# A decoder layer on eight cores: the rotation's cosine product is kept in its PSUM bank

## The edit

The cosine product is written back to the PSUM bank that it reads, and the addition takes it from there and writes `k_rot` or `q_rot`. A bank that held K or Q is now released by that addition (`rope_done`), where the cosine product released it before. The wait for the scores of an earlier step goes from the cosine product to the addition. In the turns, VectorE does the addition of Q0 ahead of the second maxima, and that of Q1 ahead of the transposes' low part and the fourth maxima; the second X and V units and a transpose with scores 2 and 3 trade places on TensorE, and ScalarE and VectorE take those units in the same order. The order of the other steps is unchanged: on VectorE the addition of K still comes right behind the cosine product of Q0.

```diff
+                def bank_free(u):
+
+                    if u < 2:
+                        return
+                    before = unit_at[u - 2]
+                    if before[0] in "KQ":
+                        pe.wait_ge(rope_done, turned_no(before) + 1)
+                    else:
+                        pe.wait_ge(proj_free, plain_no[before] + 1)
...
-                    wait(pe, proj_free, u - 1)
+                    bank_free(u)
...
                     values(turn - 2, 0)
+                    transposes(turn - 1, 0)
+                    if turn >= 1:
+                        scores(turn, 2)
+                    if turn >= 1:
+                        scores(turn, 3)
                     if turn >= 3:
                         value(turn + 1, 1)
                     if turn >= 2:
                         normed(turn + 2, 1)
-                    transposes(turn - 1, 0)
-                    if turn >= 1:
-                        scores(turn, 2)
-                    if turn >= 1:
-                        scores(turn, 3)
                     key(turn + 2)
...
-                        wait(dve, score_full, 4 * (which - 1))
                         if kind == "K":
-                            nc.vector.tensor_tensor(k_rot[:, which % 2, :], bank[:, 0:T], cos_sb[:],
-                                                    ALU.mult).then_inc(proj_free, 1)
+                            nc.vector.tensor_tensor(bank[:, 0:T], bank[:, 0:T], cos_sb[:],
+                                                    ALU.mult).then_inc(times_cos, 1)
                         else:
...
+                            both = bank.rearrange("p (a n) -> p a n", a=2)
+                            nc.vector.tensor_tensor(both, both, cos_sb[:].unsqueeze(1).to_broadcast([P, 2, T]),
+                                                    ALU.mult).then_inc(times_cos, 1)
...
-                    dve.wait_ge(proj_free, unit_no[unit] + 1)
-                    dve.wait_ge(rope_sin, 3 * which + j + 1)
+                    bank = proj_ps[:, unit_no[unit] % 2, :]
+                    dve.wait_ge(times_cos, turned_no(unit) + 1)
+                    dve.wait_ge(rope_sin, turned_no(unit) + 1)
+
+                    wait(dve, score_full, 4 * (which - 1))
                     if kind == "K":
-                        dst, add = k_rot[:, which % 2, :], swap[:, 0, 0:T]
+                        dst, one, two = k_rot[:, which % 2, :], bank[:, 0:T], swap[:, 0, 0:T]
                     else:
                         dst = q_rot[:, :, which % 2, 2 * t:2 * t + 2, :].rearrange("p b a n -> p a b n")
-                        add = swap[:, j, :].rearrange("p (a b n) -> p a b n", a=2, b=TPB)
-                    nc.vector.tensor_tensor(dst, dst, add, ALU.add).then_inc(rope_done, 1)
+                        one, two = (x.rearrange("p (a b n) -> p a b n", a=2, b=TPB) for x in (bank, swap[:, j, :]))
+                    nc.vector.tensor_tensor(dst, one, two, ALU.add).then_inc(rope_done, 1)
...
                     if turn >= 1:
                         query(turn + 1, 1)
+                    if turn >= 1:
+                        rotate_query(turn + 1, 0)
...
                     if turn >= 1:
                         maxima(turn, 2)
+                    if turn >= 1:
+                        rotate_query(turn + 1, 1)
                     pt_half(turn - 1, 0)
                     if turn >= 1:
                         key_low(turn + 1)
+                    if turn >= 1:
+                        maxima(turn, 3)
```

More of the change, by code:

```diff
@@ L102, in bass_decoder_layer, with turned_no @@
     act_no = {u: n for n, u in enumerate([u for u in projection_units() if u[0] != "A"])}
+    plain_no = {u: n for n, u in enumerate([u for u in projection_units() if u[0] not in "KQ"])}
+    unit_at = projection_units()
+    def turned_no(unit):
+        kind, which, t = unit
+        return 3 * which + (0 if kind == "K" else 1 + t)
     PROJ = ["wk", "wq0", "wv", "wq1", "wq2", "wq3"]
@@ L285, in bass_decoder_layer @@
         proj_free = sem("proj_free")
+        times_cos = sem("times_cos")
         rope_sin = sem("rope_sin")
@@ L468, in proj @@
                     name = {"K": "wk", "V": "wv"}.get(kind, f"wq{which % HK}")
-                    pe.wait_ge(proj_free, unit_no[("X", b, TPB - 1)] + 1)
+                    pe.wait_ge(proj_free, plain_no[("X", b, TPB - 1)] + 1)
                     pe.wait_ge(weight_lo, split_no[name] + 1)
@@ L523, in values @@
                     pe.wait_ge(pt_lo_done, 3 * s + (1 if blk == 0 else 3))
-                    pe.wait_ge(proj_free, unit_no[("V", b, TPB - 1)] + 1)
+                    pe.wait_ge(proj_free, plain_no[("V", b, TPB - 1)] + 1)
                     wait(pe, o_lo_done, 2 * s + blk)
@@ L613, in _ @@
                         scores(turn, 1)
+                    if turn + 1 == CTX_AFTER:
+                        ctx_spread()
                     if turn >= 2:
@@ L621, in _ @@
                     values(turn - 2, 0)
[L622 to L625, removed]
                     transposes(turn - 1, 0)
@@ L630, in _ @@
                         scores(turn, 3)
+                    if turn >= 3:
+                        value(turn + 1, 1)
+                    if turn >= 2:
+                        normed(turn + 2, 1)
                     key(turn + 2)
@@ L636, in _ @@
                     query(turn + 2, 1)
-                    if turn + 2 == CTX_AFTER:
-                        ctx_spread()
                 pe.wait_ge(rows_ready, 1)
@@ L840, in _ @@
                         exps(turn, 0)
-                    if turn >= 2:
-                        normed(turn + 2, 1)
                     if turn >= 1:
@@ L847, in _ @@
                     o_half(turn - 2, 0)
-                    if turn >= 3:
-                        value(turn + 1, 1)
                     pt_half(turn - 1, 0)
@@ L955, in proj @@
                             dve.wait_ge(tables_loaded, 48)
-                        wait(dve, score_full, 4 * (which - 1))
                         if kind == "K":
-                            nc.vector.tensor_tensor(k_rot[:, which % 2, :], bank[:, 0:T], cos_sb[:],
-                                                    ALU.mult).then_inc(proj_free, 1)
-                        else:
[L962 to L966, removed]
+                            nc.vector.tensor_tensor(bank[:, 0:T], bank[:, 0:T], cos_sb[:],
+                                                    ALU.mult).then_inc(times_cos, 1)
+                        else:
+                            both = bank.rearrange("p (a n) -> p a n", a=2)
+                            nc.vector.tensor_tensor(both, both, cos_sb[:].unsqueeze(1).to_broadcast([P, 2, T]),
+                                                    ALU.mult).then_inc(times_cos, 1)
                 def rotate(unit):
@@ L1134, in ctx_scale_of @@
                     nc.vector.tensor_reduce(amax_all[:, 1:2], proj_ps[:, u % 2, 0:P], AX.X, ALU.max).then_inc(proj_free, 1)
-                    dve.wait_ge(proj_free, u + 1)
+                    dve.wait_ge(proj_free, plain_no[("A", 0, 0)] + 1)
                     link(dve, dve_chain, dve_links, nc.vector.tensor_scalar(
@@ L1194, in _ @@
                 query(0, 1)
+                rotate_query(0, 0)
                 key(1)
-                rotate_query(0, 0)
+                rotate_query(0, 1)
                 lower_piece("wv")
-                rotate_query(0, 1)
                 key_low(0)
+                query(1, 0)
                 rotate_key(1)
-                query(1, 0)
                 maxima(0, 0)
+                query(1, 1)
                 rotate_query(1, 0)
-                query(1, 1)
                 lower_piece("wq2")
@@ L1224, in _ @@
                         normed(turn + 2, 0)
-                    if turn >= 2:
-                        normed(turn + 2, 1)
                     pt_half(turn - 2, 2)
-                    if turn >= 1:
-                        rotate_query(turn + 1, 0)
                     if turn >= 3:
@@ L1246, in _ @@
                         key_low(1)
-                    if turn >= 1:
-                        maxima(turn, 3)
-                    if turn >= 1:
-                        rotate_query(turn + 1, 1)
                     if turn >= 3:
```

## The computation

```python
def rotate_half(x):
    x1, x2 = jnp.split(x, 2, axis=-1)
    return jnp.concatenate([-x2, x1], axis=-1)

def apply_rope(u, sin, cos):
    return u * cos[None, :, None, :] + rotate_half(u) * sin[None, :, None, :]

q = jnp.dot(x, q_kernel).reshape(b, t, H, D)
k = jnp.dot(x, k_kernel).reshape(b, t, HK, D)
v = jnp.dot(x, v_kernel).reshape(b, t, HK, D)
q = apply_rope(q, sin, cos)
k = apply_rope(k, sin, cos)
...
scores = jnp.where(mask[None, :, None], scores, jnp.float32(-1e+30))
probs = jax.nn.softmax(scores, axis=-1).astype(v.dtype)
ob = jnp.einsum('bnhqk,bnkhd->bnqhd', probs, vw)
return jnp.dot(ob.reshape(b, t, H * D), out_kernel)
```

## The kernel as it stood

| what | value |
|---|---|
| median of 3 runs | 304.42 us (303.97 to 305.09) |
| profiled execution, its time | 304.04 us |
| its span on the slowest core | 302.3 us |
| spans of the 8 cores | 296.3 to 302.3 us |
| PE busy | 263.2 us (87%) |
| DVE busy | 252.6 us (84%) |
| ACT busy | 213.3 us (71%) |
| POOL busy | 188.6 us (62%) |
| chain that ended last | PE 58%, DVE 27%, issue 6%, ACT 5% |

### Its profile

How to read it: one execution, slowest core, us unless ns; L and a number is a source line. 1 busy time by engine, 2 the same in 40 slices (tenths; PEclk the granted TensorE clock), 3 DMA queues, 4 the chain that set the end, 5 groups by cost and what they waited for, 6 DMA issues and landing times.

```text
span 302.3 us, 5622 instructions; the slowest of 8 cores (296.3 to 302.3 us)
## 1 busy us (share of the span) xinstructions
PE 263.2 (87%) x1811; PEld 240.6 (80%) x1811; DVE 252.6 (84%) x653; ACT 213.3 (71%) x552; POOL 188.6 (62%) x155
## 2 busy tenths in 40 slices
PE   5669777999999989999999999999999831778996
PEld 2568676789998979999879999999998730577995
DVE  0669969999989999899999989989886377498973
ACT  1387696999996987879589887979783157033761
POOL 0048677675899768498776747677543044790980
PEclk9598899999999999999999999999999985577999
DMA  7784402000020000000080000001992000130000
GB/s 143 256 254 138 140 1 69 2 1 3 10 63 0 2 1 2 1 0 2 7 308 0 3 0 3 0 2 43 304 335 106 0 0 0 17 141 0 0 2 20
DMA packets 4781, 17.99 MB, mean 60 GB/s; under 512 B 912, under 2 KB 1808, under 8 KB 3600
## 3 DMA queue, kind: packets, MB, share of 16 engines
q1 hardware_dynamic: 4752, 17.63, 18.3%
HBM read 17.50 MB, written 0.13 MB: 58 GB/s over the span
## 4 chain that ended last, share of the span: by engine, by line
PE 58%; DVE 27%; issue 6%; ACT 5%; DMA 2%; POOL 0%; DVEq 0%; POOLq 0%
PE proj_ps L448 15%; PE acc_ps L448 12%; PE o_ps L448 8%; PE score_ps L448 5%; PE pt_ps L514 4%; PE acc L448 3%; PE score_ps L501 3%; PE up_ps L448 2%; DVE q_rot L979 2%; PE gate_ps L448 2%; DMA x_res<-x_in 2%; DVE xn L1074 2%; DVE pt_lo L936 2%; DVE q_rot L962 2%; DVE o_lo L936 2%
## 5 line engine op out<-in xcount | busy, mean ns | idle before, releaser
L774 ACT ACTIVATE probs<-probs,row_max 128x128 f32<-128x128 f32 (+1 forms) x128 | 57.2, 450 | 10.8 <-DVE row_max L998 10.1
L1379 POOL TENSOR_TENSOR swap<-swap,sin_sb 128x512 f32<-128x512 f32 x32 | 47.2, 1475 | 13.5 <-ACT swap L747 13.4
L1406 POOL TENSOR_TENSOR probs<-probs,row_inv 128x512 f32<-128x512 f32 (+1 forms) x32 | 47.9, 1499 | 11.7 <-DVE row_inv L1021 11.7
L448 PE MATMUL proj_ps<-xnt_hi,proj_hi 128*128 128x256 f32 x160 | 49.3, 308 | 4.6 <-DVE q_rot L962 2.3
L448 PE MATMUL proj_ps<-xnt_hi,proj_lo 128*128 128x256 f32 x160 | 46.9, 293 | 0.0
L448 PE MATMUL proj_ps<-xnt_lo,proj_hi 128*128 128x256 f32 x160 | 46.8, 293 | 0.0
L448 PEld LDWEIGHTS proj_ps<-xnt_hi,proj_hi 128*128 128x128 f32 x160 | 32.4, 202 | 6.6 <-DVE q_rot L962 2.7
L979 DVE TENSOR_TENSOR q_rot<-q_rot,swap 128x512 f32<-128x512 f32 x32 | 37.3, 1165 | 0.0
L448 PE MATMUL acc_ps<-out_hi,o_hi 128*128 128x256 f32 x124 | 35.0, 282 | 0.0
L448 PE MATMUL acc_ps<-out_lo,o_hi 128*128 128x256 f32 x124 | 34.7, 280 | 0.0
L448 PE MATMUL acc_ps<-out_hi,o_lo 128*128 128x256 f32 x124 | 34.6, 279 | 0.0
(11 more groups left out here) (185 smaller groups left out, 834.4 us busy)
## 6 DMA issues: line engine op xcount, KB each, us to landing
raw_late<-expert_in SPq DMA_DIRECT2D x5, 1152.0 KB, 14.7
raw_early<-expert_in SPq DMA_DIRECT2D x3, 1152.0 KB, 6.8
stage<-wq_in SPq DMA_DIRECT2D x4, 512.0 KB, 5.1
stage<-wo_in SPq DMA_DIRECT2D x4, 512.0 KB, 4.3
x_res<-x_in SPq DMA_DIRECT2D x4, 256.0 KB, 6.7
ctx_raw<-ctx_in SPq DMA_DIRECT2D x1, 1024.0 KB, 8.5
stage<-wk_in SPq DMA_DIRECT2D x1, 512.0 KB, 7.8
stage<-wv_in SPq DMA_DIRECT2D x1, 512.0 KB, 6.4
```

Source lines behind the costliest of these rows:

```text
L448: last = nc.tensor.matmul(dst, a, b_, start=start and n == 0, stop=stop and n == 2, skip_group_check=skip)
L774: last = nc.scalar.activation(p, p, ACT.Exp, bias=row_max[:, s % 2, h, blk:blk + 1], scale=-1.0, accum_out=row_sum[:, s % 2, h, blk:blk + 1])
L1379: nc.gpsimd.tensor_tensor(v, v, sin_sb[:].unsqueeze(1).to_broadcast([P, 2, T]), ALU.mult).then_inc(rope_sin, 1)
L1406: nc.gpsimd.tensor_tensor(p, p, inv, ALU.mult).then_inc(prob_norm, 1)
```

## Timing with the edit

The kernel now needs 16.3% more time.

The changed kernel takes 353.52 us (median of 5 runs) against 304.42 us: 1.163 times the time of before, with a 95% interval of 1.158 to 1.168, so 49 us slower. One of the five runs (363.75 us, two cores of one die at a granted clock of 0.86) was a slow one and is left out of the ratio. The profiled execution spans 351.4 us on the slowest core, and all eight cores lie between 347.8 and 351.4 us.

What follows compares the result with a forecast made beforehand. It took TensorE to set the pace of most turns from about 60 us on: some 6 us lost in turns TensorE led, VectorE-led turns about even, the start giving back about 2.5, so 3.5 us slower: 308 us, range 298.5 to 315.

Steps and rivals of the forecast that it cites:

- TensorE sets the pace of most turns: From about 60 us on, TensorE leads most turns, so most of VectorE's 14 us saving on Q units is off the path.
- The addition gets as short as a product that reads PSUM: On VectorE, the Q addition falls from 1113 to 683 ns, about 0.43 us for each of 32 Q units.
- Q1 waits for K's addition: In about nine turns that TensorE led, Q1 waits for K's bank: 0.4 to 1 us each, some 6 us in all.
- the wait of Q0 for the Q1 ahead of it: In the turns, Q0 likewise waits for the addition of the Q1 before it, with little room; no separate size given.
- The turns that VectorE led lose as much as they gain: Turns paced by VectorE, between about 90 and 155 us, come out about even; their excess over TensorE's work was some 4 us.
- The start gives back about 2.5 us: The start, with several long additions in its chain, gets about 2.5 us shorter.
- The way to the other side: Banks come free within the 2.27 us between Q0 and Q1: about 298 us; chance of faster 0.30.

## Afterwards

### Why the prediction was wrong

The main cause of the 49 us is that a projection bank is released by the rotation's addition, where the cosine product released it before; below, this later release is called the hold. TensorE has two such PSUM banks for its projection units (K, Q0 and Q1 of each step, and V and X, the transposed input, at the ends of a sequence). Its waits for that release rose from 4.4 to 41.4 us. With the new order of work and the cosine product still in SBUF, the hold alone took the kernel from 332.2 to 374.5 us, 42 us. The product kept in PSUM and the shorter addition gave back 21 us (374.5 to 353.5). The new order without the hold costs 28 us (304 to 332.2), 22 of them through the place of the second X and V units (310.2 us with these back at their old place). The costs don't add up: with the hold and the units at their old place the kernel took 346.4 us, so in the changed kernel their new place costs only about 7, and that with an addition of Q1 moved as well.

The forecast was 308 us, and slower was the likelier way. The wait that it named for the loss, of Q1 for K's addition, is a small part of what came.

**TensorE sets the pace of most turns, so VectorE's saving lies mostly off the path: true of five of the ten full turns compared, and no longer true under the hold.** In the kernel before, five of the ten turns between the first and the eleventh output projection had nothing but TensorE's work in their chain; VectorE stood in the chain of the other five. VectorE's work fell by 20.6 us, and its idle time took it up. But once TensorE waits for the additions, their length is on the path: the 21 us between the kernel with the hold and the long additions and the changed kernel are that saving, with the product in PSUM that allows it.

**The addition gets as short as a product that reads PSUM, 683 ns: right, to the nanosecond.** It fell from 1113 to 683 ns. The sine product on GpSimd fell with it, from 1475 to 1285 ns on the page. The Trainium skill, "SBUF — State Buffer", section "Who interferes with whom", says that a VectorE instruction with two SBUF inputs contends with a GpSimd instruction that reads SBUF, and one with at most one such input, outside its two-port modes, does not; both rows agree.

**Q1 waits for K's addition, which stands behind Q0's cosine product, and this costs 0.4 to 1 us a turn in the turns that TensorE led: right in size as a wait, but it was not all that these turns lost.** The last two full turns grew from 12.16 us each to 13.00 and 13.02, 0.85 a turn with the wait of Q0 for the Q1 ahead of it. Leaving out the sine product left both turns at 13.01 us: the wait runs through the copy of Q0, not through the sine. The other three turns that TensorE led grew by 2.4 to 3.5 us. One of them is the turn from 157 us that the prediction was worked out from; it holds X units. From output projection to output projection it took 12.45 us before and 15.90 after, and three waits of TensorE in it are:

```profile
206.11 0.44 PE L480 MATMUL proj_ps<-ident,xn 128*128 128x128 f32 x2 [0.96 <-DVE q_rot L996]
207.98 0.36 PE L456 MATMUL proj_ps<-xnt_hi,proj_hi 128*128 128x256 f32 x1 [1.43 <-DVE xnt_lo L954]
...
213.08 0.39 PE L456 MATMUL proj_ps<-xnt_hi,proj_hi 128*128 128x256 f32 x1 [0.43 <-DVE k_rot L996]
```

The last is the wait of Q1 that was forecast. The first two, of the second X unit for the bank of a Q, and of K for the low half of X, were left out.

**The turns that VectorE led lose as much as they gain: wrong, this is the first step that failed.** The five turns with VectorE in their chain grew by 20.1 us together, 2.0 to 4.7 us each (68.1 to 88.1 us). TensorE idled 2.5 us in them before and 16.1 us after, so there was little excess to win back. The prediction gave VectorE its shorter work and left the waits at the size of an ordinary turn. But where a VectorE instruction that has nothing to do with the rotation stands ahead of an addition, TensorE now waits for it too. Two rows of VectorE, at TensorE's longest wait in the changed kernel, and the row of TensorE that the wait ended in:

```profile
123.72 2.28 DVE L1143 TENSOR_REDUCE amax_row<-ctx_raw 128x1 f32<-128x2048 f32 x1
...
128.24 0.68 DVE L996 TENSOR_TENSOR q_rot<-proj_ps,swap 128x512 f32<-128x512 f32 x1
```

```profile
128.97 0.69 PE L480 MATMUL proj_ps<-ident,xn 128*128 128x128 f32 x2 [3.41 <-DVE q_rot L996]
```

The X unit needed Q0's bank; a maximum over the context of 2.28 us and the work queued behind it came first. With the late release VectorE's delays reach TensorE, TensorE's reach the scores, and the scores the maxima of VectorE, which then idles: it waited 8.9 us for `o_hi` before (12 to 240 us) and 24.9 us after (12 to 290 us).

**The start gives back about 2.5 us, since long additions stand in its chain: wrong, and the largest miss.** The first output projection came 20.1 us later. The additions got shorter, but each of the first units now waits for the addition of the unit two places ahead of it, and until 34.9 us there are no scores, values or output projections to fill that time. Up to the first output projection TensorE waited 22.3 us for additions, where it had waited 3.4 us for cosine products. With the second X and V units at their old place, the first output projection started at 78.1 us without the hold and at 97.5 us with it. The steps of a release (fill, copy, product, addition) were summed for one full turn and not for the start, where they alone set the pace.

**The new order was not given a price at all.** The second X unit was moved right ahead of the K unit that needs its low half, and the second V unit ahead of the Q unit that needs its bank. Without the hold this is 22 us (332.2 to 310.2 us with the units back), mostly three waits of 3.3 to 4.0 us of a K unit for X and four of 1.6 to 2.2 us of a unit behind V, one of which the kernel before had too. In the changed kernel it is a small part. The order is not free to choose there, though: with the order of before, TensorE's second X unit would wait for an addition of Q1 that VectorE does only after scores that stand behind that unit on TensorE; this is read from the code and was not tried.

**The way to the other side, VectorE's lead bringing the additions forward into the 2.27 us between Q0 and Q1: did not happen.** In the last full turn Q1 started on the heels of K's addition, 4.05 us after Q0's start where it had been 3.63 us, although VectorE had idled 1.20 us just before the cosine product ahead of that addition. It waited for ScalarE's copy of Q0; a lead of VectorE doesn't shorten that.

The hold costs in the start and in the turns alike: between the kernel with the new order alone and the one with the hold added, the profiled spans differ by 40.9 us, 18.8 up to the first output projection and 23.4 in the ten turns, with 1.3 us less in the rest. What stays open is how much is TensorE's lower clock after idling. Of the 49.1 us, 35.0 are idle time of TensorE and 14.1 are longer busy time for the same instructions; from 12 us to the first output projection the granted clock was 0.93 before and 0.86 after, in the five turns that VectorE led 1.00 and 0.94. No run held the clock fixed.

### What to carry to other kernels

A gain on a full engine has to be set against the time for which the change keeps a shared buffer: here 20.6 us less work on VectorE went with 37 us more of TensorE's waits for two PSUM banks (4.4 to 41.4 us). Work out the time from filling a bank to its release, step by step through every engine's order, and compare it with the work that stands between two uses of that bank, not only in the steady turn but in the start and in each turn that has a special unit. A release that moves behind another engine's program order also brings all that stands ahead of it in that order.

### What was not expected of the hardware

The product that reads a PSUM bank and writes back into it took 698 ns for 128x512, and the one that writes SBUF 683: the write back into PSUM cost almost nothing. The addition that reads one operand from PSUM took 683 ns in the mean. On two SBUF operands its length varied: over the whole kernel before, 680 to 2590 ns with a mean of 1165, and with the hold, the new order and the product in SBUF 680 to 2661 with a mean of 997. In the latter kernel twelve of the 32 additions of Q ran while the trace shows no instruction of GpSimd, and each took 0.68 or 0.69 us; every one above 0.7 us ran beside an instruction of GpSimd.

Idle time of TensorE cost more than itself. Twelve products that took 1.70 us at 19.72 us, at a granted clock of 1.00, took 2.94 us at 26.91, at 0.50, after waits of 2.61 and 1.91 us, and the mean granted clock of 60 to 80 us was 0.83 where it had been 1.00. The kernel before had such stretches too: between 19 us and its first output projection 29 products of K and Q units ran at this pace, in the changed kernel 42.
